# Layer 0's spline steps regrouped on ScalarE, and sixteen batches written out in every attention stage

**Profiler page.** How to read it: one execution, slowest core, us unless ns; L and a number is a source line. 1 busy time by engine, 2 the same in 40 slices (tenths; PEclk the granted TensorE clock), 3 DMA queues, 4 the chain that set the end, 5 groups by cost and what they waited for, 6 DMA issues and landing times. The chain is left out here.

```text
span 3167.9 us, 62705 instructions
## 1 busy us (share of the span) xinstructions
PE 2850.7 (90%) x20592; PEld 2156.5 (68%) x20592; DVE 1593.9 (50%) x4239; ACT 1276.2 (40%) x3555; POOL 512.2 (16%) x441
## 2 busy tenths in 40 slices
PE   6888877999999999789899995799997999859998
PEld 4665555566666666566677665799995666658887
DVE  4665563455555555435677775223324777532222
ACT  4555552243344334321455552233334676412221
POOL 1444451000000000000111110122220000002222
PEclk8999988999999999859999996899998999859999
DMA  3000001000000000010000000899991000038886
GB/s 108 15 10 15 15 1 64 7 12 7 11 11 11 6 11 6 27 37 0 18 15 15 15 10 24 315 330 323 330 314 42 20 19 19 16 121 282 281 284 220
DMA packets 92813, 268.48 MB, mean 85 GB/s; under 512 B 25977, under 2 KB 51723, under 8 KB 78315
## 3 DMA queue, kind: packets, MB, share of 16 engines
q1 hardware_dynamic: 75434, 244.63, 22.6%
q0 software_dynamic: 13632, 18.62, 2.9%
q10 hardware_dynamic: 3616, 3.67, 0.4%
HBM read 250.23 MB, written 18.48 MB: 85 GB/s over the span
## 5 line engine op out<-in xcount | busy, mean ns | idle before, releaser
L2141 PE MATMUL e_ab_ps<-e_xT,e_w 128*128 128x128 f32 (+1 forms) x3968 | 467.8, 278 | 5.1 <-DMA e_w<-in_L2f_w 3.2
L728 PEld LDWEIGHTS a_full_ps<-ident,a_probs 112*125 112x125 f32 x2688 | 370.2, 190 | 149.9 <-issue 53.7
L2141 PEld LDWEIGHTS e_ab_ps<-e_xT,e_w 128*128 128x128 f32 (+1 forms) x3968 | 454.1, 189 | 24.1 <-issue 13.1
L728 PE MATMUL a_full_ps<-ident,a_probs 112*125 112x112 f32 x2688 | 425.1, 283 | 25.7 <-ACT a_kT L793 9.3
L1061 DVE COPY a_pT<-a_full_ps 125x448 f32<-125x448 f32 x448 | 277.1, 621 | 333.7 <-PE a_full_ps L728 332.8
L826 ACT ACTIVATE a_probs<-a_masked,a_negmax 112x375 f32<-112x375 f32 x512 | 305.4, 598 | 287.4 <-DVE a_negmax L1035 287.4
L622 PE MATMUL a_full_ps<-attention_room 128*128 128x375 f32 x1024 | 373.8, 493 | 1.1 <-DVE a_v L1006 0.6
L630 PE MATMUL a_full_ps<-attention_room 128*125 128x256 f32 (+1 forms) x960 | 335.0, 478 | 27.7 <-ACT a_qT L818 18.6
L1035 DVE CUSTOM_DVE_ANT_0 a_masked<-a_sc_ps,a_mask_add 112x375 f32<-112x375 f32 x512 | 249.9, 546 | 54.3 <-PE a_sc_ps L715 36.9
L826 ACT ACTIVATE a_probs<-a_sc_ps,a_negmax 112x375 f32<-112x375 f32 x384 | 217.0, 576 | 145.4 <-DVE a_negmax L1041 145.2
L746 PEld LDWEIGHTS a_o_ps<-a_pT,a_v 125*32 125x32 f32 (+1 forms) x5376 | 163.8, 118 | 126.9 <-issue 86.7
(11 more groups left out here) (247 smaller groups left out, 3653.0 us busy)
## 6 DMA issues: line engine op xcount, KB each, us to landing
e_w<-in_L2f_w SPq DMA_DIRECT2D x105, 1024.0 KB, 6.6
e_w<-in_L3f_w SPq DMA_DIRECT2D x72, 704.0 KB
e_w<-in_L3f_w SPq DMA_DIRECT2D x36, 768.0 KB, 5.8
attention_room<-in_ctxT SPq DMA_DIRECT2D x64, 375.0 KB, 3.1
e_b<-in_L2f_b SPq DMA_DIRECT2D x35, 128.0 KB, 8.3
p_rows<-r_kept SPq DMA_DIRECT2D x32, 112.0 KB, 1.8
p_sums<-x_all ACTq DMA_DIRECT2D x2, 1792.0 KB, 17.9
attention_room<-in_L0x_spline_wT SPq DMA_DIRECT2D x1, 2048.0 KB, 10.3
```

Of the source, the lines that this page charges most:

```text
L728: mm = pe.transpose(full_ps[0:KT, bank_of["turn", i, k], (j % 4) * S:(j % 4 + 1) * S], probs[:, i % 2, a, t * KT:(t + 1) * KT], ident[0:S, ...
L2141: mm = pe.matmul(ab_ps[0:rows[f], (par * FC + f) % RING, i * SLOTS:(i + 1) * SLOTS], w[:, par, c, f * P:f * P + rows[f]], xT[:, c, :], sta ...
```

**Old kernel.**

- time, median of 3 runs: 3165.02 us (3159.35 to 3167.05)
- the profiled execution: 3169.7 us, span 3167.9 us, mean granted clock 0.938
- PE busy: 2850.7 us (90%)
- PEld busy: 2156.5 us (68%)
- DVE busy: 1593.9 us (50%)
- ACT busy: 1276.2 us (40%)
- POOL busy: 512.2 us (16%)

**Computes.**

```python
def _L0_xattn_ref(visual_tokens, top_k_report_tokens, wq, bq, wk, bk, wv, bv, ln_g, ln_b, kan_base_w, kan_spline_w, kan_spline_scaler):
    ...
    q = visual_tokens @ wq.T + bq
    res = q
    k = top_k_report_tokens @ wk.T + bk
    v = top_k_report_tokens @ wv.T + bv
    ...
    attn = jax.nn.softmax(jnp.einsum('bhqd,bhkd->bhqk', qh, kh) * d ** (-0.5), axis=-1)
    out = jnp.einsum('bhqk,bhkd->bhqd', attn, vh)
    out = out.transpose(0, 2, 1, 3).reshape(B, Nv, d)
    out = _layernorm(res + out, ln_g, ln_b)
    return _kan_linear(out, kan_base_w, kan_spline_w, kan_spline_scaler, _grid())
...
x = x + jnp.tanh(g_xattn[0]) * _L0_xattn_ref(_layernorm(x, axis=-1), ctx_1024, ...)
x = x + jnp.tanh(g_ffn[0]) * _L0_ffn_ref(_layernorm(x, axis=-1), ...)
...
```

**Modification.** Every attention stage is written out for all sixteen batches, without the loop. In layer 0 the layer norm's transpose moves behind the second turn, ahead of the KAN output. On ScalarE the two Relu steps for 1 - d and their squares of batch t - 1 move from the short cycle of the next step to the end of the long cycle, behind those for 2 - d; the first turn's copy moves ahead of the exponentials; in the short cycle the exponentials stand between the projection copies. VectorE and GpSimd get a new order of the same operations.

```diff
--- before.py
+++ after.py
@@ -177,15 +177,9 @@
 SKP = SK + 1
 
 
-def batches(eng, body, lead, tail):
-
-    body(-1, 1)
-    for b in range(lead):
-        body(b, b % 2)
-    with eng.Fori(lead // 2, B // 2 - 1, 1) as j:
-        body(j * 2, 0)
-        body(j * 2 + 1, 1)
-    for b in range(B - 2, B + tail):
+def batches(eng, body, tail):
+
+    for b in range(-1, B + tail):
         body(b, b % 2)
 
 
@@ -193,7 +187,7 @@
 
 CYCLES = {
     0: [[[("xT",)], [("k", 0)], [("q", 0), ("oback",)], [("v", 0, 0), ("k", 1)]],
-        [[], [("lnt",)], [("kan",)], [("v", 1, 0), ("qtok",), ("v", 2, 0), ("rest",)]]],
+        [[], [], [("lnt",), ("kan",)], [("v", 1, 0), ("qtok",), ("v", 2, 0), ("rest",)]]],
     1: [[[], [("v", 0, 0), ("v", 0, 1)], [("v", 1, 0)], [("v", 1, 1)]],
         [[], [("v", 2, 0), ("v", 2, 1)], [("out",)], [("xT",)]],
         [[], [("k", 0), ("q", 0)], [("k", 1), ("k", 2)], [("k", 3)]],
@@ -214,7 +208,7 @@
 
 
 KAN_RES, KAN_VAR, KAN_RESN, KAN_LNT, KAN_DIST, KAN_EARLY = 1, 4, 5, 7, (8, 9), 10
-KAN_SILU, KAN_CUBE1, KAN_LATE = 0, (1, 2), 3
+KAN_SILU, KAN_CUBE1, KAN_LATE = 2, (0, 1), 3
 KAN_TANH, KAN_ABS, KAN_ACTS_EARLY = 0, (1, 2), 3
 KAN_NEAR2, KAN_NEAR1, KAN_SQ1, KAN_ACTS_LATE = (0, 1), (2, 4), (3, 5), 6
 KAN_SQ2, KAN_CUBE2, KAN_BASES, KAN_POOLS = (0, 2), (1, 3), (4, 5), 6
@@ -240,7 +234,7 @@
     late = layer != 1
     divided = late and not kan
     cycles = CYCLES[layer]
-    lead, tail = (4, 2) if kan else (2, 1)
+    tail = 2 if kan else 1
     ring, places = [], 0
     for i in range(NG):
         for pos in range(TURNS + 1):
@@ -568,10 +562,11 @@
                         for c in range(DC):
                             square(t - 2, c)
                             cube(t - 2, c)
+                    if exists(t - 2):
+                        add_bases(t - 2, 0)
                     if exists(t - 1):
                         kan_early(t - 1)
                     if exists(t - 2):
-                        add_bases(t - 2, 0)
                         add_bases(t - 2, 1)
                     if exists(t + 2):
                         power(t + 2)
@@ -592,7 +587,7 @@
 
                 if kan:
                     power(0)
-                batches(pool, kan_body if kan else body, lead, tail)
+                batches(pool, kan_body if kan else body, tail)
 
             @block.tensor
             def _(pe):
@@ -767,7 +762,7 @@
                     for c in range(OC):
                         mm = pe.matmul(o_ps[0:S, 0:D], bvb[:, c, :], wo[:, c, :], start=(c == 0), stop=(c == OC - 1))
                     mm.then_inc(s_bv.sem, 1)
-                batches(pe, body, lead, tail)
+                batches(pe, body, tail)
 
             @block.scalar
             def _(act):
@@ -855,12 +850,19 @@
                     act.wait_ge(s_ka2.sem, s_ka2.at(b, KAN_NEAR1[c]))
                     act.activation(sq1[:, c], near1[:, c], ACT.Square).then_inc(s_ka2.sem, 1)
 
-                def kan_early(b):
+                def bend_over(b):
                     act.wait_ge(s_k1.sem, s_k1.at(b, KAN_LNT))
                     act.activation(bend[:], lnT[:], ACT.Tanh, scale=0.5).then_inc(s_ka1.sem, 1)
-                    for c in range(DC):
-                        act.wait_ge(s_k1.sem, s_k1.at(b, KAN_DIST[c]))
-                        act.activation(dist[:, c], dist[:, c], ACT.Abs).then_inc(s_ka1.sem, 1)
+
+                def absolute(b, c):
+                    act.wait_ge(s_k1.sem, s_k1.at(b, KAN_DIST[c]))
+                    act.activation(dist[:, c], dist[:, c], ACT.Abs).then_inc(s_ka1.sem, 1)
+
+                def near_one(b, c):
+                    if has(b, 1):
+
+                        act.wait_ge(s_kp.sem, s_kp.at(b - 1, KAN_BASES[c]))
+                    near(b, c, near1, 1.0)
 
                 def copies(t, par, i, pos):
                     for u in uses_at(t, i, pos):
@@ -869,34 +871,32 @@
                 def kan_body(t, par):
                     groups = ahead(t, par, 0)
                     copies(t, par, 0, 0)
-                    if exists(t - 2):
-                        near(t - 2, 0, near1, 1.0)
-                        square(t - 2, 0)
+                    if exists(t):
+                        copy_turn(t, 0)
+                    if exists(t - 1):
+                        copy_o(t - 1, 0)
                     for group in groups:
                         exps(*group, (0, 1))
-                    if exists(t - 1):
-                        copy_o(t - 1, 0)
-                    if exists(t):
-                        copy_turn(t, 0)
+                    copies(t, par, 0, 1)
                     for group in groups:
-                        exps(*group, (2, 3))
-                    copies(t, par, 0, 1)
-                    if exists(t - 2):
-                        near(t - 2, 1, near1, 1.0)
-                        square(t - 2, 1)
+                        exps(*group, (2,))
                     copies(t, par, 0, 2)
+                    for group in groups:
+                        exps(*group, (3,))
                     copies(t, par, 0, 3)
                     groups = ahead(t, par, 1)
-                    for group in groups:
-                        exps(*group, (0, 1))
                     if exists(t):
                         copy_turn(t, 1)
                     for group in groups:
-                        exps(*group, (2, 3))
+                        exps(*group, (0, 1, 2, 3))
                     if exists(t - 1):
-                        kan_early(t - 1)
-                        near_two(t - 1, 0)
-                        near_two(t - 1, 1)
+                        bend_over(t - 1)
+                        for c in range(DC):
+                            absolute(t - 1, c)
+                            near_two(t - 1, c)
+                        for c in range(DC):
+                            near_one(t - 1, c)
+                            square(t - 1, c)
                     copies(t, par, 1, 3)
 
                 def body(t, par):
@@ -917,7 +917,7 @@
 
                 if kan:
                     act.wait_ge(s_setup.sem, 2)
-                batches(act, kan_body if kan else body, lead, tail)
+                batches(act, kan_body if kan else body, tail)
 
             @block.vector
             def _(dve):
@@ -1081,20 +1081,23 @@
                     hold(s_x.sem, s_x.at(b))
                     dve.bn_stats(core.row_stats[:, b, :], x_all[:, b, :]).then_inc(s_stats.sem, 1)
 
-                def kan_early(b, par, part):
+                def kan_residual(b):
+                    dve.wait_ge(s_oback.sem, s_oback.at(b))
+                    back_ps = full_ps[0:S, bank_of[("oback",)], 0:D].rearrange("s (h d) -> s h d", d=hd)
+                    dve.tensor_tensor(res[:].rearrange("s (h d) -> s h d", d=hd), back_ps,
+                                      rinv[:].unsqueeze(2).to_broadcast([S, heads, hd]), ALU.mult).then_inc(s_k1.sem, 1)
+
+                def kan_variance(b, par):
                     def done(ins, k):
                         ins.then_inc(s_k1.sem, 1)
                         hold(s_k1.sem, s_k1.at(b, k))
-                    if part == 0:
-                        dve.wait_ge(s_oback.sem, s_oback.at(b))
-                        back_ps = full_ps[0:S, bank_of[("oback",)], 0:D].rearrange("s (h d) -> s h d", d=hd)
-                        dve.tensor_tensor(res[:].rearrange("s (h d) -> s h d", d=hd), back_ps,
-                                          rinv[:].unsqueeze(2).to_broadcast([S, heads, hd]), ALU.mult).then_inc(s_k1.sem, 1)
-                        dve.wait_ge(s_k1.sem, s_k1.at(b, 0))
-                        done(dve.tensor_tensor(res[:], res[:], qtok[:, par, :], ALU.add), KAN_RES)
-                        done(dve.bn_stats(stats2[:], res[:]), KAN_RES + 1)
-                        done(dve.bn_aggr(mv2[:], stats2[:]), KAN_RES + 2)
-                        dve.tensor_scalar(rstd2[:], mv2[:, 1:2], EPS, None, ALU.add).then_inc(s_k1.sem, 1)
+                    dve.wait_ge(s_k1.sem, s_k1.at(b, 0))
+                    done(dve.tensor_tensor(res[:], res[:], qtok[:, par, :], ALU.add), KAN_RES)
+                    done(dve.bn_stats(stats2[:], res[:]), KAN_RES + 1)
+                    done(dve.bn_aggr(mv2[:], stats2[:]), KAN_RES + 2)
+                    dve.tensor_scalar(rstd2[:], mv2[:, 1:2], EPS, None, ALU.add).then_inc(s_k1.sem, 1)
+
+                def kan_early(b, par, part):
                     if part == 1:
                         dve.wait_ge(s_pow2.sem, s_pow2.at(b))
                         dve.tensor_scalar(resn[:], res[:], mv2[:, 0:1], rstd2[:, 0:1], ALU.subtract, ALU.mult)\
@@ -1140,35 +1143,37 @@
                         kan_setup()
                     for group in ahead(t, par, 0):
                         row_max(*group)
+                    if exists(t - 2):
+                        kan_cube(t - 2, 0)
                     if exists(t):
                         copy_turn(t, 0, 1)
-                    if exists(t - 2):
```

(25 more changed lines are left out.)

**Effect.** New time over old: 0.9775, so faster.

The changed kernel takes 3093.35 us (median of 4 runs, 3090.05 to 3098.28) against 3164.34 us: the ratio is 0.9775, 95% interval 0.9762 to 0.9787, that is 71 us less.

A forecast was written before the change was run, and what follows sets the result against it. In layer 0's attention TensorE was taken as nearest the limit, stopped by ScalarE's copies. Gains of 53 us (layer 0), 8 (layer 1) and 3 (layers 2 and 3) make 64, less 4 is 60: 3105 us, range 3080 to 3142.

The forecast's parts named there:

- ScalarE's waits go nearly whole: Layer 0's attention: TensorE's waits for ScalarE's copies, 4.32 us a batch, should nearly all go.
- A new wait for the layer norm's scaling, about 1 us: Layer 0's attention: scaling now stands behind the row maxima and may cost TensorE about 1 us a batch, an estimate.
- 3.3 us a batch, 53 us in layer 0: Layer 0's attention: 4.3 us of waits gone less about 1 us new, 53 us over sixteen batches.
- 4 us off for the first and last batches: Taken off the 64 us gain because the pipeline fills and drains in the first and last batches.
- Layer 1, 8 us from the loop: Layer 1's attention: without loops, gaps of 0.44 and 0.87 us go, 1.3 us in each of about six iterations.
- Layers 2 and 3, about 3 us: Attention of layers 2 and 3: little to win, counted as 3 us.
- The way to the slower side: Layer 0: longer spline run delays v copies and spline bases, TensorE waits 5 to 6 us a batch; slower 0.04.

**Why the forecast held, and where its terms were off.**

The forecast was 3105 us, range 3080 to 3142, and 3093.35 were measured; its 60 us were to come 53 from layer 0, 8 from layer 1 and 3 from layers 2 and 3, with 4 taken off.

**The cause.** ScalarE does its steps one after another, and in the kernel before four Relu and Square steps of the splines, 3.8 us, stood ahead of the copies that TensorE waits for: that of the first transposed turn, which frees a PSUM bank, and that of the transposed queries, qT. In the written-out kernel, moving these four steps alone to the long cycle took the time from 3146.85 to 3106.93 us and layer 0's batch from 27.35 to 24.27. With the copies moved ahead of the exponentials as well the batch came to 22.58 and the time to 3084.43 us. The copies moved alone gained nothing (3147.73 us): TensorE's waits fell by 1.2 us a batch, but the granted clock fell in most batches and took that back (the v and k matmuls took 4.0 us instead of 2.3). So the copies' place pays once the spline steps are out of the way. By the waits alone the two parts would nearly add up (3.1 and 1.2 us against 4.8 for both); what keeps the copies from paying alone is the clock. With the loop put back, the whole new order gives batches of 22.8 us too (3100.95 us in all), so the loop was not the cause in layer 0.

**ScalarE's waits go nearly whole: right.** 4.32 us a batch of waits for ScalarE had been counted; 0.18 is left.

**A new wait for the layer norm's scaling, about 1 us: right in kind.** TensorE waits 0.77 us a batch for the scaled rows (resn), which VectorE now makes behind the row maxima. With VectorE's, GpSimd's and the transpose's old places this wait is gone, and the kernel takes 3084.43 us instead of 3093.35 (ratios to before 0.9748 and 0.9775, whose intervals just touch). A regular batch differs by only 0.2 us, since the old places have a wait of 0.23 of their own; in twelve batches that is under 3 us. The rest lies at layer 0's start and end and in other stages, whose code is the same in both, and is not shown to be that part's doing: with that part in and the loop put back, layer 0 took 524.3 us, written out 527.8, and 520.4 without that part. Which of its moves costs the 0.2 us was not tried.

**3.3 us a batch, 53 us in layer 0: too small, through errors of both signs.** Layer 0 got 64.6 us shorter. A regular batch gained 4.7 us, not 3.3. Two small waits that were not in the sum also went, 0.43 us for the keys' copy (kT) and 0.23 for the update of x, and the new wait was 0.77 and not 1. With the 0.18 that stays this makes 4.0 us by the rows. The other 0.7 are not in the waits that the rows show. One place where part of it lies: in the timeline before,

```profile
179.25 0.59 PE L728 MATMUL a_full_ps<-ident,a_probs 112*125 112x112 f32 x4
...
180.94 1.12 PE L652 MATMUL a_full_ps<-attention_room,a_xT 128*112 128x256 f32 x4 [0.23 <-DVE x_all L1077]
...
182.85 0.90 PE L715 MATMUL a_sc_ps<-a_kT,a_qT 32*112 32x375 f32 x8
```

the last turn and three projections took 3.60 us with a wait of 0.23 in them; after,

```profile
184.30 0.59 PE L723 MATMUL a_full_ps<-ident,a_probs 112*125 112x112 f32 x4
...
187.42 0.90 PE L710 MATMUL a_sc_ps<-a_kT,a_qT 32*112 32x375 f32 x8
```

they took 3.12: 0.48 less. So a wait can cost more than its row shows; the ends of matmuls are modelled in these rows, which may be why. Three of the batches before took about 29.9 us instead of 27.5, at a lower granted clock (0.62 from 245 to 250 us); without them about 7 us more were won, which the forecast's sum leaves out.

**4 us off for the first and last batches: far too little.** Sixteen batches at 4.7 us would have been 75. But the first three gained nothing: from the first q matmuls to the fourth it took 58.1 us before and 59.8 after,

```profile
74.88 1.48 PE L647 MATMUL a_full_ps<-a_xT,attention_room 128*128 128x112 f32 x8 [1.91 <-ACT a_pT L832]
```

```profile
76.63 1.85 PE L642 MATMUL a_full_ps<-a_xT,attention_room 128*128 128x112 f32 x8
```

(both kernels start their first at 16.79 us), and from the last q matmuls to layer 1's scores only about 2 us were won. So the gain is that of the twelve batches between, and that layer 0 came within 12 us of the forecast is in part luck: the gain of a batch was put too low, and the batches that have it too many.

**Layer 1, 8 us from the loop: right in size, wrong in reason.** Layer 1 got 7.9 us shorter. But with layer 0 alone written out and layer 1's loop kept, layer 1 lost its gaps as well (905.4 us against 915.8), and the kernel took 3145.5 us, no more than the 3146.85 with all loops gone. The gap at the loop's end was a stall of VectorE of up to 3.8 us with no releaser, which was there in the two kernels with every loop and not in the one that had layer 0's code written out ahead of it. The fetching changed too: one of the two instruction queues moved 49 packets instead of 70 (the other 71 instead of 61). The page "Runtime: NRT & Kernel Launch" of the Trainium skill, section "Instruction fetch mechanics", says that a taken branch to code outside the engine's small window of instructions has to fetch it first; a stall that depends on where the code lies agrees with that, but no run here moved the code by itself, so this cause is argued and not shown.

**Layers 2 and 3, about 3 us: it did not come.** Layer 2 went from 881.8 to 882.1 us, and the rest to the end stayed within 1 us.

**The way to the slower side did not come about.** The fear was that the longer run of spline steps would delay the copies of v and the spline bases by 5 to 6 us a batch, to about 3175 us. The run ends in time: the v copy behind it starts at 185.97 us, and no wait of TensorE for ScalarE behind it shows in a regular batch but the 0.18 us for qT.

Writing out alone, in the old order, was worth 17 us; the forecast had 8 for it in layer 1 and about 3 in layers 2 and 3. In the traces layer 0 won 13 of it and layer 1 10, but the traced execution before was 5 us over its median and the written-out one 3 under. Layer 0's share is mostly the low-clock stretches; why they went is open.

**What to carry to other kernels.**

On an engine that works in order, a small share of busy time (ScalarE: 40%) says nothing about when a copy is done: look at what stands ahead of the copy that frees the busiest engine's buffer, and move long work that nobody awaits behind it, to the cycle where that engine has work of its own. Try such parts singly and together, since one may pay only after the other. Multiply a gain per batch only by the batches that can have it: here the first three gained nothing. And if a loop shows a stall at its end, see whether the same loop stalls behind other code too before blaming the loop.

**What the runs showed of the hardware that had not been expected.**

Less waiting need not mean less time: with the copies moved alone TensorE waited about 3.5 us a batch instead of 4.7 (1.9, 1.4, 0.8, 0.4 and 0.2), yet the granted clock was below 1.00 in most of layer 0's 20 us windows. In one of 5 us it was 0.66, that is partly at 1.2 and partly at 2.4 GHz, behind 5 us in which the engine worked for 2.76; this gave the gain back (4.0 us instead of 2.3 for the same matmuls). With the old order, written out, waits of 1.9 and 1.4 us stood in every batch, and from the fourth batch on each took 27.35 us; in the kernel before, with the loop, nearly the same waits (2.0 and 1.4) came with a lower clock in some batches only. The page "TensorE: Matmul & The Clock Gate" of the Trainium skill, section "What's actually happening", says that the slow clock is the default and that activity releases it; the traces agree that the clock falls behind idle stretches, but the amount of idle time in a batch did not tell here which batches it hit.
